# A graph network and two expert layers on one core: eleven row buffers for messages, shared tiles ahead of the routed ones, stores and gathers over 128 partitions

## The edit

Message rows now pass through eleven buffers; six of them lie in the memory of the last layer's first weights (pre), whose loads begin at the end of the message stage. All five shared tiles run first, in one product with the router's weights; the further tile is an item of the stream; each ranking is split over two items; the row stores and the result gathers span 128 partitions, and each store of a result tile is cut at row 120.

```diff
+ZRING = 11
+SH = T                                   # was 3
+ITEMS = [(None, t) for t in range(SH)] + [(e, j) for e in range(NE) for j in range(RT)] + [(MORE_OF, 0)]
...
+            pre = sb("pre", [128, SHARED + OWN13 + 2 * OWN2], f32, late)
...
+            zrows = [b[:, :] for b in zg] + [pre[:, n * D:(n + 1) * D] for n in range(ZRING - len(zg))]
...
-                    if q >= 5:
-                        pool.wait_ge(msg_ready, q - 4)
-                    pool.indirect_dma_start(zg[q % 5][:, :], None, z_rows,
+                    if q >= ZRING:
+                        pool.wait_ge(msg_ready, q - ZRING + 1)
+                    pool.indirect_dma_start(zrows[q % ZRING], None, z_rows,
...
-            sp.wait_ge(msg_used, 30)
+            sp.wait_ge(h1_ready, 1)
             for n, name in enumerate(("L1_ffn_s1", "L1_ffn_s3")):
...
-            sp.dma_start(xn_dram.rearrange("(t p) d -> p t d", p=P), xn).then_inc(xn_stored, 16)
+            sp.dma_start(xn_dram.rearrange("(t p) d -> p t d", p=128), xn_all[:, :, :]).then_inc(xn_stored, 16)
...
-                sp.dma_start(out[t * P:(t + 1) * P, :], x_res[:, t, :]).then_inc(out_stored, 16)
+                for first, end in ((0, EVEN), (EVEN, P)):
+                    sp.dma_start(out[t * P + first:t * P + end, :], x_res[first:end, t, :]).then_inc(out_stored, 16)
...
-            yg += [b[0:P, :] for b in fx[1:]] + [sb("yg9", [P, D], f32, g)[:, :]]
+            yg += [b[:, :] for b in fx[1:]] + [sb("yg9", [128, D], f32, g)[:, :]]
...
-                ROOTS_FIRST = 2
+                ROOTS_FIRST = 1
...
-            logits("route2", wr_sb, NE, 6)
+            for t in range(T):
+                for k in range(K):
+                    mm = pe.matmul(PS[0:P, t * BANK:t * BANK + 2 * F + NE], xT[:, k, t * P:(t + 1) * P], s13[:, k, :],
+                                   start=(k == 0), stop=(k == K - 1))
+                mm.then_inc(inner_full, 1)
...
-                    k = n - NE // 2 - 1
-                    if 0 <= k < NE:
-                        rank(k)
+                for part in range(2):
+                    k = ranked(n - 1 - part)
+                    if k is not None:
+                        rank(k, part)
...
-            further_tiles(pe, further_expert, f_n, MANY2)
-            experts(OWN, len(ITEMS))
+            further_tiles(pe, further_expert, f_n, MANY2 - 1)
```

More of the change, by code:

```diff
@@ L28 @@
 FEW = 4
+ZRING = 11
+CIDX_TABLE, IN_ROW_TABLE, PRES_TABLE, INV_TABLE, ZROW_TABLE, EPLACE_TABLE, MORE_TABLE = range(1, 8)
+EVEN = 120
 BARE, MIXED = 1, 5
@@ L44 @@
     ("messages", [2, 1, 1, 1]), ("turn5", [2, 2, 1, 1]), ("wgcn", [2, 1, 1, 1]), ("gcn", [2, 1, 1, 1]),
-    ("turn6", [2, 2, 1, 1]), ("route2", [1, 0, 0, 0]),
-    ("places", [0, 0, 0, 1]), ("lists2", [0, 0, 0, NE // 2]), ("ranks2", [0, 0, 0, NE]),
-]
-SH = 3
-ITEMS = [(None, t) for t in range(SH)] + [(e, j) for e in range(NE) for j in range(RT)] + [(None, t) for t in range(SH, T)]
-OWN = SH + NE * RT
+    ("turn6", [2, 2, 1, 1]),
+    ("places", [0, 0, 0, 1]), ("slot3", [0, 0, 0, NE // 2 + NE + 1]),
+]
+SH = T
+MORE_OF = NE
+ITEMS = [(None, t) for t in range(SH)] + [(e, j) for e in range(NE) for j in range(RT)] + [(MORE_OF, 0)]
+OWN = SH + NE * RT + 1
+LISTS_AT = [None, None, SH, SH + 1]
+RANKS_FROM = SH
+MORE_AT = SH + 5
+SLOT3 = {("lists", 0): 0, ("lists", 1): 1}
+for _n in range(SH, OWN):
+    if _n in LISTS_AT:
+        SLOT3["lists", LISTS_AT.index(_n)] = len(SLOT3)
+    if _n == MORE_AT:
+        SLOT3["more", 0] = len(SLOT3)
+    if (_n - RANKS_FROM) % 2 == 0 and (_n - RANKS_FROM) // 2 < NE:
+        SLOT3["rank", (_n - RANKS_FROM) // 2] = len(SLOT3)
 RING = 3
@@ L55, with ranked @@
 MANY2 = 4 * -(-2 * N * MORE // (4 * ((RT + MORE - 1) * 128 + 1)))
+def ranked(n):
+    k, rest = divmod(n - RANKS_FROM, 2)
+    return k if rest == 0 and 0 <= k < NE else None
 def at(i, b, per, more=0):
@@ L223, in build @@
         act_more, dve_more, pe_more = sem("act_more"), sem("dve_more"), sem("pe_more")
-        in_row_ready, eplace_ready, cleared, grec_blank = sem("in_row_ready"), sem("eplace_ready"), sem("cleared"), sem("grec_blank")
+        cleared, grec_blank = sem("cleared"), sem("grec_blank")
         rec_stored, grec_loaded, grow_ready = sem("rec_stored"), sem("grec_loaded"), sem("grow_ready")
-        more_ready, rows_loaded = sem("more_ready"), sem("rows_loaded")
-        gathered = [sem(f"gathered{b}") for b in range(5)]
+        rows_loaded = sem("rows_loaded")
+        gathered = [sem(f"gathered{b}") for b in range(ZRING)]
         msg_hi, msg_ready, msg_used, hot_ready = sem("msg_hi"), sem("msg_ready"), sem("msg_used"), sem("hot_ready")
@@ L322, in build @@
         with late:
[L324 to L327, removed]
+            SHARED, OWN13, OWN2 = K * (2 * F + NE), K * 2 * F, 2 * D
+            pre = sb("pre", [128, SHARED + OWN13 + 2 * OWN2], f32, late)
+            s13 = pre[:, 0:SHARED].rearrange("p (k f) -> p k f", k=K)
+            w13 = [pre[:, SHARED:SHARED + OWN13].rearrange("p (k f) -> p k f", k=K)]
+            s2, w2e_0 = (pre[0:HC, SHARED + OWN13 + n * OWN2:SHARED + OWN13 + (n + 1) * OWN2].rearrange("p (c d) -> p c d", c=2) for n in range(2))
+            w2e = [w2e_0]
             g = ExitStack()
@@ L356, in build @@
             yb = [sb(f"yb{b}", [128, D], f32, g) for b in range(2)]
-            inlist2 = [sb(f"inlist2_{b}", [P, T, RT * 128], bf16, g) for b in range(2)]
+            inlist2 = [sb(f"inlist2_{b}", [P, T, RT * 128], bf16, g) for b in range(4)]
             earlier = sb("earlier", [P, T, N], f32, g)
@@ L371, in build @@
             f_n = sb("f_n", [1, 1], i32, g)
-            xrow2 = sb("xrow2", [128, NE, RT], u32, g)
-            yg = [b[0:P, :, :].rearrange("p k f -> p (k f)")[:, i * D:(i + 1) * D] for b in w13[1:] for i in range(3)]
-            yg += [b[0:P, :] for b in fx[1:]] + [sb("yg9", [P, D], f32, g)[:, :]]
+            xrow2 = sb("xrow2", [128, NE + 1, RT], u32, g)
+            yg = [b[:, :, :].rearrange("p k f -> p (k f)")[:, i * D:(i + 1) * D] for b in w13[1:] for i in range(3)]
+            yg += [b[:, :] for b in fx[1:]] + [sb("yg9", [128, D], f32, g)[:, :]]
         def extra_of(eng, m, what, first=0):
@@ L379, in extra_of, with later_expert @@
             return eng.value_load(more_at[0:1, what, first:MANY][:, bass.ds(m, 1)], min_val=low, max_val=high)
+        def later_expert(eng, m, what):
+            low, high = ((0, NE - 1), (RT, RT + MORE - 1))[what]
+            return eng.value_load(f_at[0:1, what, 1:MANY2][:, bass.ds(m, 1)], min_val=low, max_val=high)
         def further_tiles(eng, tile, number=rest_n, most=MANY - EXTRA):
@@ L684, in _ @@
             pool.wait_ge(xn_stored, 32)
-            for n in range(NE * RT):
+            for n in range(NE * RT + 1):
                 e, j = ITEMS[SH + n]
@@ L956, in y_out @@
                 act.dma_start(y_dram[k * 128:(k + 1) * 128, :], yb[k % 2][:, :]).then_inc(y_stored[k % 2], 16)
[L958 to L979, removed]
@@ L981, in _, with shared_gate, shared_turned @@
-            experts(0, OWN)
+            def shared_gate(t):
+                act.wait_ge(inner_full, t + 1)
+                step.do(act.activation(sgate[:, t, :], PS[0:P, t * BANK:t * BANK + F], ACT.Silu))
+                act.sem_inc(gate_ready, 1)
+            def shared_turned(t):
+                act.wait_ge(h_turned, t + 1)
+                if t >= 2:
+                    act.wait_ge(outer_full, t - 1)
+                step.do(act.activation(hhT[t % 2][:, :, 0:P], slot(3)[0:HC, BANK:BANK + 256].rearrange("p (c n) -> p c n", c=2)[:, :, 0:P], ACT.Copy))
+                act.sem_inc(hT_ready, 1)
@@ new lines, in _ @@
+            for t in range(T):
+                shared_gate(t)
+            shared_turned(0)
+            router(2)
+            for t in range(1, T):
+                shared_turned(t)
+            take_x(SH)
+            for n in range(SH, OWN + 1):
+                if n + 1 < OWN:
+                    take_x(n + 1)
+                if n < OWN:
+                    act.wait_ge(inner_full, n + 1)
+                    step.do(act.activation(gate[n % 2][:, :], slot(1)[:, 0:F], ACT.Silu))
+                    act.sem_inc(gate_ready, 1)
+                if n > SH:
+                    y_out(n - 1)
+                if n < OWN:
+                    act.wait_ge(h_turned, n + 1)
+                    step.do(act.activation(hhT[n % 2][:, :, :], slot(1)[0:HC, BANK:BANK + 256].rearrange("p (c n) -> p c n", c=2), ACT.Copy))
+                    act.sem_inc(hT_ready, 1)
+                k = ranked(n)
+                if k is not None:
+                    act.wait_ge(full[3], BEFORE["slot3"][3] + SLOT3["rank", k] + 1)
+                    step.do(act.activation(srow[k % 2][:, :, :], psT(3)[0:P, :, 0:P], ACT.Copy))
+                    act.sem_inc(free[3], 1)
+                    act.sem_inc(srow_ready, 1)
@@ L1335, in _, with route @@
             norm(2, x_res)
-            def route(n, stage, bias):
```

(200 more changed lines are left out.)

180 lines of the change are left out of this document (71 added, 109 removed).

## The program it belongs to

```python
# L1_gnn: rows summed by (relation, destination), one matrix per relation
agg = segment_sum(x[src], edge_type * n + dst); mean = agg / max(cnt, 1)
h1  = einsum("rni,rio->no", mean, W_rel) + x @ W_root + b_rgcn
xw  = h1 @ W_gcn                       # then a degree-normalised sum over edges
...
# L1_ffn: 8 experts, top 2, capacity ceil(n*2/8*1.25); and one shared expert
probs = softmax(flat @ Wr); topk_p, topk_i = top_k(probs, 2)
order = argsort(-score, axis=1)[:, :capacity]
routed rows: (silu(row @ w1[e]) * (row @ w3[e])) @ w2[e] * weight
shared = (silu(flat @ s1) * (flat @ s3)) @ s2
out = routed + shared
```

## The kernel as it stood

| what | before |
|---|---|
| time, median of 3 runs (lowest, highest) | 1797.72 us (1788.34, 1799.6) |
| profiled execution: its own time, its span | 1787.34 us, 1785.5 us |
| TensorE matmul busy | 1520.3 us (85%) |
| VectorE, ScalarE, GpSimd busy | 943.2, 523.8, 579.0 us |
| chain that ended last, by engine | PE 64%, DVE 19%, DMA 7% |
| chain, gathers of message rows (zg) | 3% |
| chain, the two lines of ranking (L1752, L1753) | 2% and 2% |

### One profiled run, no edit

One profiled execution on the slowest core, in us unless ns is written; L12 is line 12 of the kernel. 1 busy time (PEld: TensorE's weight loads), 2 busy tenths in 40 slices (PEclk: granted clock), 3 DMA queues, 4 the chain that ended last, 5 costly groups with the idle time before them and its releaser, 6 DMA issues.

```text
span 1785.5 us, 23582 instructions
## 1 busy us (share of the span) xinstructions
PE 1520.3 (85%) x8188; PEld 1211.8 (68%) x8188; DVE 943.2 (53%) x2147; ACT 523.8 (29%) x561; POOL 579.0 (32%) x500
## 2 busy tenths in 40 slices
PE   8999857657759999489999999999898789699873
PEld 7888457645446655389999999999665555565542
DVE  5544968833442470256666556666266722359602
ACT  0001034410111100055555555555244520123220
POOL 0000477777756640032222222222245700111002
PEclk9998968878869998789999999999898899699987
DMA  7007200000052010277777788777578810336424
GB/s 188 18 0 37 78 2 2 1 2 1 1 162 55 2 6 0 97 264 265 273 278 269 279 286 288 266 272 264 204 257 277 254 35 0 123 109 182 148 93 138
DMA packets 113629, 244.44 MB, mean 137 GB/s; under 512 B 31402, under 2 KB 53095, under 8 KB 113469
## 3 DMA queue, kind: packets, MB, share of 16 engines
q1 hardware_dynamic: 77165, 137.23, 24.6%
q0 software_dynamic: 23872, 72.19, 14.7%
q10 hardware_dynamic: 12528, 34.22, 4.8%
HBM read 202.83 MB, written 45.20 MB: 139 GB/s over the span
## 4 chain that ended last, share of the span: by engine, by line
PE 64%; DVE 19%; DMA 7%; issue 4%; ACT 4%; POOL 1%; DVEq 0%; ACTq 0%; SPq 0%; POOLq 0%; PEldq 0%
PE PS L2082 21%; PE PS L1849 7%; PE PS L2044 5%; PE PS L2012 4%; PE PS L1883 4%; PE PS L2231 3%; DMA zg<-z_dram,grow 3%; DVE e L1014 3%; DMA xg<-xn_dram,xrow 3%; PE PS L2072 2%; PE PS L2242 2%; DVE compared L1752 2%; PE PS L1982 2%; DVE compared L1753 2%; PE PS L2213 2%
## 5 line engine op out<-in xcount | busy, mean ns | idle before, releaser
L625 POOL DMA_INDIRECT xg<-xn_dram,xrow x70 | 120.6, 1723 | 468.0 <-DVEq L1189 355.8
L2082 PE MATMUL PS<-whi,xhi 128*128 128x384 f32 x840 | 220.3, 343 | 2.3 <-DVEq L1511 2.3
L1014 DVE TENSOR_TENSOR wlo<-raw,whi 128x2304 fp32r<-128x2304 f32 x72 | 184.6, 2564 | 57.8 <-ACTq L826 50.5
L2082 PE MATMUL PS<-whi,xlo 128*128 128x384 f32 x840 | 214.8, 336 | 0.0
L2082 PE MATMUL PS<-wlo,xhi 128*128 128x384 f32 x840 | 214.4, 336 | 0.0
L824 ACT ACTIVATE whi<-raw 128x2304 fp32r<-128x2304 f32 x72 | 153.7, 2135 | 24.2 <-DMA xn_dram<-xn 10.6
L2082 PEld LDWEIGHTS PS<-whi,xlo 128*128 128x128 f32 x840 | 152.7, 189 | 0.0
L2082 PEld LDWEIGHTS PS<-wlo,xhi 128*128 128x128 f32 x840 | 152.5, 189 | 0.0
L2082 PEld LDWEIGHTS PS<-whi,xhi 128*128 128x128 f32 x840 | 148.5, 189 | 2.6 <-DVEq L1511 2.6
L1014 DVE TENSOR_TENSOR xlo<-PS,xhi 128x768 fp32r<-128x768 f32 x70 | 67.0, 958 | 139.9 <-ACTq L835 134.9
L1849 PE MATMUL PS<-hot_dr,hot_s 125*125 125x512 bf16 (+9 forms) x880 | 135.0, 302 | 5.9 <-DVE hot_dr L1059 5.9
(11 more groups left out here) (360 smaller groups left out, 2491.6 us busy)
## 6 DMA issues: line engine op xcount, KB each, us to landing
raw<-in_L_gnn_W_rel SPq DMA_DIRECT2D x72, 1152.0 KB, 7.7
z_dram<-xn ACTq DMA_DIRECT2D x70, 384.0 KB, 7.4
raw<-in_L_ffn_w SPq DMA_DIRECT2D x12, 576.0 KB, 5.7
y_dram<-yb ACTq DMA_DIRECT2D x17, 384.0 KB, 3.6
w2e<-in_L_ffn_w SPq DMA_DIRECT2D x9, 576.0 KB, 4.9
gw<-in_L_gnn_W SPq DMA_DIRECT2D x2, 2304.0 KB, 27.1
fw<-in_L_ffn_w SPq DMA_DIRECT2D x8, 576.0 KB
fw<-in_L_ffn_w SPq DMA_DIRECT2D x1, 4608.0 KB
```

The source lines that it names most:

```text
L625: pool.indirect_dma_start(xg[b][j][:, :], None, xn_dram, bass.IndirectOffsetOnAxis(ap=xrow[:, b, j:j + 1], axis=0)).then_inc(x_gathered[b] ...
L1014: return dve.tensor_tensor(o, a, b, op)
L2082: mm = pe.matmul(slot(q)[:, s * BANK:s * BANK + HALF], a[:, k, :], wt[:, k, s * HALF:(s + 1) * HALF], start=(k == 0 and part == 0), stop=( ...
```

## A guess before measuring

Gather latency in the message stage, VectorE's ranking in the routed part and the further tile running alone were taken to set the end, plus the row store. 17 + 24 + 8 + 3 = 52 us off 1798: 1746 us, range 1720 to 1774.

## Timing with the edit

| | before | after |
|---|---|---|
| time, median of 4 runs (lowest, highest) | 1796.32 us (1788.34, 1799.6) | 1740.03 us (1734.64, 1743.27) |
| profiled execution: its time, its span | 1787.34, 1785.5 us | 1741.33, 1739.5 us |
| TensorE busy, VectorE busy | 1520.3, 943.2 us | 1506.0, 940.7 us |

The account below looks back on a forecast made before the run.

Parts of the forecast that it names:

- four terms: Over the whole kernel: message stage 17 us, routed part with its front 24, row store 8, last result store 3 less.
- Message stage: Gathers of message rows: 1.6 us each instead of 1.83, over some 75 gathers, 17 us less.
- Ranking split over two items: Routed part of the last layer: splitting each expert's ranking over two items takes 8 x 2.61 = 21 us off.
- the 7.33: Routed part: time in us of an item that TensorE bounds, against 9.94 where VectorE ranks one expert per item.
- Further tile (the one for the expert that overflows) in the stream: End of the routed part: the tile no longer runs alone, some 20 us against 7.33, saving about 13 us.
- Ten us back at the front: Ahead of the routing: two shared tiles move there and routing waits for all five shared products, costing 10 us.
- 24 forecast: Routed part and its front together: ranking 21 and further tile 13 less, 10 us back, so 24 us less.
- Row store over 128 partitions: Row store on the chain: 17.28 us over 125 partitions, estimated 9 over 128, so 8 us less.
- Last result store: End of the kernel: the last store of results may give 3 us.
- The rival of the forecast: Transfers already bind the message stage; low-clock shared products delay the first routed tile: about 1815 us, chance of slower 0.03.

## Afterwards

### Why the prediction was right, and where a step failed

The forecast was 1746 us (1720 to 1774), 52 us off; 1740 was measured, 56 off (ratio 0.9686, 0.9659 to 0.9713). The time came out, in part by luck: of its four terms one was put down to the wrong part of the change and came out 4 us too large, one was made of two errors that nearly cancel, and one was a third of its size, which made up for the rest.

No single cause carries the 56 us. The largest is the routed part of the last layer, 22 us net in the traces before and after (no ranking sets the pace any more, the further tile runs in the stream); then the message stage, 13 (its weight loads are gone and its gathers no longer stand still); the end, 10, and the row store ahead of the relations, 9.5 (both over 128 partitions instead of 125).

*Message stage: forecast 17 less, because eleven buffers hide latency and 3.4 MB of weight loads leave the stage; measured 12.9 less (155.6 to 142.7 us), and 18 to 19 less in three other traces with this stage and eleven buffers.* The size held, the credit to the buffers did not: the step that failed is that fewer us per gather come from more gathers in flight. With five buffers and all else changed the kernel took 1734.7 us, no more than with eleven. With five buffers and the weight loads back inside the stage it took 1750.3, and the stage 156 us again. The stage moved 254 to 256 GB/s before, after, and in both of these runs, and 3.5 MB at that rate are 13.9 us. So where the gathers are not held up, the bytes set its length. That the transfers bind it at every moment is not shown: the DMA engines are 0.79 busy on average, and the chain after the change runs through the issue of gathers on GpSimd and the splits on VectorE too.

What the prediction did not see there is a number in the diff: one root product (x @ W_root for one tile) ahead of the first messages and not two. Before, the second one held TensorE for 9.4 us while all five buffers were full, and the gathers stood still for 7.7 us. With the late loads alone, in the kernel before, the standstill stayed (7.2 us); the stage fell to 151.9 us only, and the time by 8. With late loads, two root products and five buffers the kernel took 1745.0 us (stage 147.3); with two and eleven buffers 1736.6 (stage 140.8). Either more buffers or one root product fewer removes the standstill, and the change does both. With the loads inside the stage it made no difference: with five buffers, 155.6 us with two root products and 156.4 with one.

*Ranking split over two items: forecast 8 x (9.94 - 7.33) = 21 less, from an item paced by VectorE to one paced by TensorE.* The step that failed is the 7.33. An item that carries a ranking also carries the spread of that expert's scores over the partitions on TensorE, 1.09 us, and has a pitch of 8.42 us even with the split, so the traces allow 8 x 1.52 = 12. Ranking whole again, in consecutive items, made the changed kernel 15 us slower, give or take some 10 (routed stream 155.2 us against 140.2), the row tables between two rankings included.

*Further tile (the one for the expert that overflows) in the stream: forecast 13 less.* By the trace of before it was 20.5 us against 7.33, which is 13; done by itself in the changed kernel it cost 17, since its list then waits for a ranking that ends with the stream.

*Ten us back at the front, for all five shared products ahead of the routing: measured 2.0 in this pair of traces, about 5 over all.* From the start of the last addition to the third block's x until the first routed product 60.9 us passed before and 62.9 after; eight traces with the new front took 62.8 to 66.8 us, two with the old one 60.9 and 58.6. The separate product for the router's logits, which took 11.9 us of the chain before (1539.76 to 1551.65), is now eight columns of the shared product, and outer products and lists fill the wait for the routing. Too much gain and too much cost in the same term: 24 forecast, 21.7 measured (23.7 less in the stream, 2.0 more ahead of it).

*Row store over 128 partitions: forecast 8, measured 9.5 (17.3 to 7.8 us).* The duration is right, though the forecast gave its 9 us for the new store without working; the store is on the chain in every trace. With 125 rows 0.31 of the 16 DMA engines were busy in it, with 128 rows 0.79. The Trainium skill, page "DMA: Bandwidth & Descriptors", section "Why a DMA increments its semaphore by 16 and not by 1", states that a transfer runs on the largest number of engines up to 16 that divides the size of the slowest dimension (above size 1) on both of its sides. By that, 125 rows get five engines and 128 get sixteen; the trace agrees, five of 16 are 0.31. Whether all 9.5 us reach the end is not shown: the relations' first gather started at 759.7 us before and 759.3 after, since the changed kernel came to the store 9 us later, and what comes before the store varies by 8 us between executions of equal code.

*Last result store: forecast 3, measured 10.4 for the end as a whole.* The term was mis-sized because only the last store was thought of. Before, five stores of 375 KB ran at 0.26 of the DMA engines and 104 GB/s, and the last ended 10.9 us after the last addition; now 3.6. The rest, 3 us, is put down by the traces to the gathers, most of which issue every 1.25 us and not every 1.5, and to additions that no longer wait for the two last shared tiles; no run takes these two apart. With row stores, result gathers and result stores over 125 rows again the trace showed both losses, 9.5 us at the row store and 9.8 at the end, but the time grew by 11 only (interval some 9 either way). Part of the row store's gain may be lost ahead of the relations; that stays open.

The rival of the forecast (transfers bind the message stage, and the shared products at a low clock push the routed tiles back, 1815 us) was half right about the stage: its bytes do count. But the change also took bytes away, and the front cost 2 to 5 us. The shared products did not run at a low clock: the 60 products for all five tiles and the router took 20.0 us at a granted clock of 1.00. In the kernel before, the router's own 60 small products took 11.9 us at 0.54, and the first shared tile's twelve 7.0 us, where twelve later ones took 3.9.

### What to carry to other kernels

Where a stage moves about the same GB/s whatever its buffers, count the bytes in it, and look for loads that only happen to be there: they can go where the DMA queues idle. More buffers pay where a consumer stands still, so look for the standstill itself, a gap of the gathering engine with all buffers full, and for what the consumer did meanwhile. And before a split of one engine's work is priced by the best pitch seen, look at what else an item with that work makes the other engines do.

### What the runs showed of the hardware

With TensorE starting early, five gathers of 384 KB in flight gave 255 GB/s over the whole message stage, eleven 254 to 265 in four traces. An indirect gather of 125 rows occupies GpSimd longer than one of 128: 1.19 to 1.21 us for all ten result gathers of the kernel before, 0.95 for eight of the ten after the change. With the result gathers of the changed kernel put back to 125 rows, eight of ten took 1.19 to 1.22 us.
